# Feature-major instead of sample-major layout of the dot products' operand in a recommendation tower

### What is the reference?

```python
e = jnp.stack([tbl_0[ids[:, 0]], ..., tbl_26[ids[:, 26]]], axis=1)      # 2048 x 27 x 128
dot = jnp.einsum('bnd,bmd->bnm', e, e)
z = dot.reshape(2048, 27 * 27)[:, idx]                                  # the 351 pairs i < j
h = jnp.concatenate([z, dense_ctx], axis=1)
h = jnp.maximum(h @ W_top1 + b_top1, 0.0)                               # 367 -> 512
h = jnp.maximum(h @ W_top2 + b_top2, 0.0)                               # 512 -> 256
y = h @ W_top3                                                          # 256 -> 1
```

### What does the change do?

`eT` is laid out as features x samples instead of samples x features. The copies into it now read and write runs of 128 samples; before, they wrote the samples' 4 or 8 features next to each other and read them at a step. The matmuls of the dot products now read their 27 weights columns and their 27 moving columns at a step of 128 elements (512 bytes), where they read 27 adjacent elements before. Number, shape and order of all instructions stay.

```diff
-        eT = sb("eT", [128, TILE, FEATURES])
+        eT = sb("eT", [128, FEATURES, TILE])
...
-                nc.scalar.copy(eT[:, :, a:a + fs],
-                               turned[(NB * t + j) % 2][:, 0:fs * TILE].rearrange("p (f b) -> p b f", f=fs))\
+                nc.scalar.copy(eT[:, a:a + fs, :],
+                               turned[(NB * t + j) % 2][:, 0:fs * TILE].rearrange("p (f b) -> p f b", f=fs))\
                   .then_inc(turned_copied, 1)
...
-                nc.scalar.copy(eT[:, :, NG:FEATURES],
+                nc.scalar.copy(eT[:, NG:FEATURES, :],
                                pickedT[:, bass.ds(s % 2, 1), :, t * TILE:(t + 1) * TILE]
-                               .rearrange("p o f b -> p b (o f)")).then_inc(picked_placed, 1)
+                               .rearrange("p o f b -> p (o f) b")).then_inc(picked_placed, 1)
...
-                nc.vector.tensor_copy(eT[:, :, NG:FEATURES],
-                                      pickedT[:, WHOLE % 2, :, t * TILE:(t + 1) * TILE].rearrange("p f b -> p b f"))\
+                nc.vector.tensor_copy(eT[:, NG:FEATURES, :],
+                                      pickedT[:, WHOLE % 2, :, t * TILE:(t + 1) * TILE])\
                   .then_inc(picked_placed, 1)
...
-                        nc.vector.tensor_copy(eT[:, :, a:a + fs],
-                                              turned[1][:, 0:fs * TILE].rearrange("p (f b) -> p b f", f=fs))\
+                        nc.vector.tensor_copy(eT[:, a:a + fs, :],
+                                              turned[1][:, 0:fs * TILE].rearrange("p (f b) -> p f b", f=fs))\
                           .then_inc(vector_turned_copied, 1)
...
                         op = nc.tensor.matmul(dots[h][g * 32:g * 32 + FEATURES, q * FEATURES:(q + 1) * FEATURES],
-                                              eT[:, b, :], eT[:, b, :], start=True, stop=True, tile_position=(0, 32 * g))
+                                              eT[:, :, b], eT[:, :, b], start=True, stop=True, tile_position=(0, 32 * g))
```

### What did one profiled run look like?

The page is one execution under the profiler, slowest core; times in us unless marked ns, Lnnn a source line. Parts: engine busy times, 40 slices in busy tenths (PEclk is TensorE's granted clock), DMA queues, the critical chain, the costliest instruction groups (busy, mean ns, idle before and its releaser), DMA issues.

```text
span 430.2 us, 12214 instructions
## 1 busy us (share of the span) xinstructions
PE 340.5 (79%) x5208; PEld 235.8 (55%) x5208; DVE 182.8 (43%) x290; ACT 153.0 (36%) x230; POOL 300.3 (70%) x308
## 2 busy tenths in 40 slices
PE   1968964979889954998998899989995178889546
PEld 0645743757657541665673566756644135457446
DVE  3864943546955940364450862744511101212100
ACT  2342435262432611644442435444432113234212
POOL 5887877777777777777777777777777777776000
PEclk9995998697969995999999899999998579999787
DMA  4442642222222564222223642222236522445030
GB/s 119 151 141 72 166 122 57 52 57 54 56 57 52 142 177 120 58 52 58 55 55 105 193 146 57 52 58 52 57 84 190 153 55 57 113 128 108 15 69 0
DMA packets 43449, 38.35 MB, mean 89 GB/s; under 512 B 21349, under 2 KB 36052, under 8 KB 43392
## 3 DMA queue, kind: packets, MB, share of 16 engines
q0 software_dynamic: 9728, 19.94, 18.2%
q1 hardware_dynamic: 33366, 17.46, 14.8%
q10 hardware_dynamic: 306, 0.20, 0.2%
HBM read 28.72 MB, written 8.86 MB: 87 GB/s over the span
## 4 chain that ended last, share of the span: by engine, by line
PE 47%; DMA 14%; ACT 10%; POOL 10%; issue 9%; SPq 7%; DVE 1%; POOLq 0%; ACTq 0%
PE pick L564 12%; PE pick L565 10%; PE dots L587 10%; POOL rows L254 10%; PE layer L614 8%; DMA grams<-z 6%; SPq L308 4%; ACT eT L377 4%; PE turned L539 3%; DMA zT<-grams 2%; ACT eT L370 2%; DMA rows<-in_tbl,index 2%; DMA b2s<-in_b 2%; PE idb L548 2%; ACT z L408 2%
## 5 line engine op out<-in xcount | busy, mean ns | idle before, releaser
L254 POOL DMA_INDIRECT rows<-in_tbl,index x304 | 300.1, 987 | 95.5 <-issue 91.7
L488 DVE TENSOR_SCALAR onehot<-idb,row_of 125x512 fp32r<-125x512 f32 x192 | 130.0, 744 | 122.7 <-PE pick L565 98.8
L564 PE MATMUL pick<-onehot,hi 125*128 125x512 f32 x224 | 98.8, 441 | 1.4 <-DVE onehot L488 1.0
L565 PE MATMUL pick<-onehot,lo 125*128 125x512 f32 x224 | 94.4, 421 | 0.0
L587 PE MATMUL dots<-eT 128*27 128x27 f32 x4096 | 59.3, 196 | 20.0 <-issue 13.3
L587 PEld LDWEIGHTS dots<-eT 128*27 128x27 f32 x4096 | 48.2, 106 | 36.1 <-issue 31.2
L539 PE MATMUL turned<-ident,rows 128*128 128x128 f32 x304 | 45.4, 286 | 23.4 <-ACT eT L370 15.1
L564 PEld LDWEIGHTS pick<-onehot,hi 125*128 125x128 f32 x224 | 46.6, 208 | 20.3 <-issue 5.9
L614 PE MATMUL layer<-zT,w1s 125*128 125x512 f32 (+5 forms) x90 | 42.2, 613 | 18.1 <-DMA zT<-grams 16.6
L539 PEld LDWEIGHTS turned<-ident,rows 128*128 128x128 f32 x304 | 34.9, 144 | 39.3 <-issue 21.8
L565 PEld LDWEIGHTS pick<-onehot,lo 125*128 125x128 f32 x224 | 46.7, 208 | 9.4
(11 more groups left out here) (43 smaller groups left out, 155.0 us busy)
## 6 DMA issues: line engine op xcount, KB each, us to landing
grams<-z SPq DMA_DIRECT2D x12, 540.0 KB
rows<-in_tbl,index POOLq DMA_INDIRECT x304
z<-in_tbl SPq DMA_DIRECT2D x8, 500.0 KB
zT<-grams SPq DMA_DIRECT2D x9, 234.0 KB
last_grams<-z SPq DMA_DIRECT2D x4, 270.0 KB
last_grams<-z SPq DMA_DIRECT2D x8, 135.0 KB
w2s<-in_w SPq DMA_DIRECT2D x1, 512.0 KB
w1s<-in_w SPq DMA_DIRECT2D x2, 250.0 KB
```

The source lines that it names most:

```text
L254: pool.indirect_dma_start(rows[:, t % 2, a, :], None, tables[f], bass.IndirectOffsetOnAxis(ap=index[:, t, f:f + 1].bitcast(U32), axis=0),) ...
L488: nc.vector.tensor_scalar(onehot[:, i % RING, :], spread_out, row_of[:, i:i + 1], None, ALU.is_equal).then_inc(onehot_ready, 1)
L564: nc.tensor.matmul(bank[:, :], hi[:, part], onehot[:, i % RING, :], start=c == 0, stop=False)
L565: nc.tensor.matmul(bank[:, :], lo[:, part], onehot[:, i % RING, :], start=False, stop=c == CHUNKS[k] - 1).then_inc(onehot_used, 1)
```

### How long did it take before?

| | |
|---|---|
| median of 3 runs | 433.2 us (429.45 to 438.78) |
| profiled execution, its own time | 432.03 us |
| span of the profile | 430.2 us |
| PE busy | 340.5 us (79%) |
| PEld (weight loads) busy | 235.8 us (55%) |
| POOL busy | 300.3 us (70%) |
| DVE busy | 182.8 us (43%) |
| ACT busy | 153.0 us (36%) |
| granted TensorE clock, mean | 0.909 |
| first and last gather issued by POOL | 3.65 us, 395.15 us |

### What did the forecast say?

POOL's gathers and TensorE, nearly balanced, were taken to bound the kernel. 20 us of TensorE lag, 10 us of it free, plus 2 us of tail less 1 us for copies gave 430 + 11 = 441 us, range 429 to 490.

### Faster or slower?

New time over old: 1.045, so slower.

The changed kernel took 451.44 us (median of 4 runs, 449.38 to 454.33) against 431.87 us for the kernel before in the same comparison: a ratio of 1.045 with a 95% interval of 1.0392 to 1.0507. The span of its profiled execution is 447.6 us, against 430.2 us. All ratios use only executions within 1.5% of the fastest of their own kernel, so they can differ a little from the quotient of the medians.

What follows compares the result with a forecast made beforehand.

Steps and rivals of the forecast that it cites:

- The size of a half: TensorE's dot products of half a tile: if stepped reads halve its rate, about 3.3 us instead of 1.83 us.
- The shorter copies: Copies into `eT`: picked features about 0.9 us off each of 12, bankfuls 654 to about 590 ns; 1 to 1.5 us a tile.
- TensorE's lag at tile 13: TensorE's delay by tile 13: 3 us more a tile less 1.5 us given back, 13 x 1.5 = 20 us.
- The free 10 us: Tile 13's turns end near 362 us, tile 15's gathers begin near 372.6 us, so about 10 us of TensorE delay costs nothing.
- The start of the sum: The kernel's time before the change, taken as 430 us, to which 11 us were added to give 441 us.
- The tail: After POOL's gathers, some 34 us: about 2 us more for slower dot products, less 1 us for shorter copies.
- The reason for the slow read: Stepping through SBUF costs ScalarE nearly twice per element (1963 ns), VectorE much less (1284 ns); TensorE might fall to half rate.

### Why the forecast had the direction right and the size too small

The main cause: at a step of exactly 512 bytes, a half (the 64 dot products of half a tile of samples) takes 3.36 us on TensorE, where it took about 1.8 to 2.0 us with adjacent elements, and TensorE's own path sets the end. With 16 bytes of padding, so that the step is 528 bytes and no instruction changes, a half takes mostly 2.0 to 2.2 us and the kernel 432.63 us, a ratio of 0.9885 to the kernel before, against 1.045 with 512 bytes. With the stepped reads put into the old kernel alone, the ratio was 1.0656; with the new copies alone, 0.9929. And 1.62 us of other TensorE work ahead of each half, with adjacent reads, gave 1.0439.

**The size of a half: right.** The forecast took it that TensorE would fall to half its rate and a half would take 3.3 us. It took 3.36 us. By the end of tile 12 the dot products had kept TensorE busy for 86.0 us instead of 47.9 us, 38.1 us more, where the forecast had 13 times 3 us.

**The shorter copies: right in length, over-sized in worth.** The copy of the picked features went from 1963 to 1048 ns, that of a bankful (up to four turned features) from 654 to 586 ns. That they would be worth little while POOL's stream of gathers sets the end was right too: alone they gave 0.7%. But the forecast let them give 1.5 us a tile back to TensorE, 19.5 us by tile 13. TensorE's waits ahead of turns for copies into the operand array fell by only 4.3 us in the whole run, from 15.1 to 10.8 us. The two kernels with stepped reads, with the old copies and with the new ones, had ratios of 1.0656 and 1.045; that difference is some 9 us or 0.6 us a tile, an estimate from the two ratios. Also, VectorE's copy of the picked features went from 1284 to 678 ns, so stepping cost it the same factor of 1.9 as ScalarE, and not much less, as the forecast read it.

**TensorE's lag at tile 13: 20 us forecast, 14.5 us measured.** The turns of tile 13 (TensorE's transposes of its gathered rows) ended at 362.17 us before (361.24 + 0.93 us) and at 376.67 us after. The kernel before, then the changed one:

```profile
361.24 0.93 PE L539 MATMUL turned<-ident,rows 128*128 128x128 f32 x7
...
375.74 0.93 PE L539 MATMUL turned<-ident,rows 128*128 128x128 f32 x7
```

Of the 38.1 us that the dot products took longer, 23.6 us had been saved elsewhere by then. The forecast had 19.5 us saved, but all of it by the copies. That the two lie near each other is luck: gaps ahead of dot products that are put down to issue shrank by 3.8 us, TensorE's other matmuls took 6.9 us less, at a mean granted clock of 0.94 instead of 0.91 over that stretch, and waits for the layers' input and for gathered rows fell by 2.3 and 2.0 us.

**The free 10 us: this step failed.** The forecast saw that the gathers of tile 15 begin 10 us after the turns of tile 13 that they need, and took 10 us off TensorE's lag. That is how late TensorE may be before POOL has to wait, and it never came to that: in the changed kernel POOL waited for TensorE not once. But TensorE's work does not have to go over POOL to reach the end. Its own slack was to be read from its own waits, and at the last tile it had next to none. The kernel before, TensorE's timeline (in brackets the idle time before the instruction and its releaser):

```profile
392.20 1.89 PE L614 MATMUL layer<-h,w2s 128*128 128x256 f32 x8
393.93 1.89 PE L614 MATMUL pick<-h,w2s 128*128 128x256 f32 x8
395.66 0.60 PE L539 MATMUL turned<-ident,rows 128*128 128x128 f32 x4
396.38 1.02 PE L614 MATMUL idb<-h,w3s 128*1 128x256 f32 x4
397.85 0.55 PE L539 MATMUL turned<-ident,rows 128*128 128x128 f32 x3 [0.44 <-DMA rows<-in_tbl,index]
```

The last gathered rows made TensorE wait 0.44 us. Between tile 13's turns and the last of tile 15's it had the dot products of two tiles and two rounds of layers to do, and did them without any other pause for gathered rows. The same place in the changed kernel:

```profile
412.51 0.60 PE L539 MATMUL turned<-ident,rows 128*128 128x128 f32 x4
413.24 1.02 PE L614 MATMUL idb<-h,w3s 128*1 128x256 f32 x4
414.19 0.55 PE L539 MATMUL turned<-ident,rows 128*128 128x128 f32 x3
```

The wait is gone, and the last turn starts 16.3 us later: the 14.5 us of tile 13 are all still there, and 1.8 us more. None of the 10 us was free.

**The start of the sum.** The forecast added its 11 us to 430 us, the span of the profile, and gave the sum as the kernel's time, though the median time was 433.2 us. Span against span, 11 us were forecast and 17.4 us measured. The forecast's sum without the 10 us is 430 + 20 + 1 = 451 us of span against 447.6 us measured. That it comes so near is partly luck, since 20 us stood for 14.5.

**The tail: right in the sum, by luck.** The forecast had 2 us more for the last dot products and 1 us less for the copies. From the start of the last turn to the end, the kernel before took 32.35 us and the changed one 33.41 us, 1.1 us more. But from the start of the last tile's dot products to their end it was 7.4 us before (399.09 to 406.49) and 7.85 us after (415.44 to 423.29), so the first term was over-sized. Before, 4.4 us of that were gaps put down to issue (2.39 and 2.01 us); the slower matmuls run in what were gaps.

**Where the 17.4 us of span come from.** TensorE's busy time rose from 340.5 to 378.8 us, by 38.3 us. The dot products took 46.5 us more (59.3 to 105.8) and everything else on TensorE 8.2 us less. Most of the latter are the matmuls that pick features, 441 to 426 ns and 421 to 408 ns in the mean; the mean granted clock over the run was 0.939 instead of 0.909. From 76 to 80 us of the changed kernel, after TensorE had waited 2.23 us for a copy, the granted clock was 0.50, the lower of its two levels (1.2 GHz), and such a matmul took 0.63 us; at 1.00 (2.4 GHz) it took 0.39 us. TensorE's idle time fell from 89.7 to 68.8 us, by 20.9 us, and 38.3 - 20.9 = 17.4. Of the waits, those for issue ahead of dot products fell from 13.3 to 4.9 us, for copies into the operand array ahead of turns from 15.1 to 10.8 us, for gathered rows from 7.8 to 5.4 us and for the layers' input from 16.6 to 14.3 us.

**The stretched neighbours: not foreseen, and not the cause.** Beside the halves, ScalarE's copy from PSUM took 3.1 us and more instead of 0.59 us, VectorE's one-hots 1077 ns on average over the run instead of 744, and most gathers 1.1 to 1.8 us instead of 0.94. POOL's last gather began 15.4 us late, 15.3 us of it because the gathers took longer (315.4 us in sum instead of 300.1), which looks like the explanation. It isn't: with TensorE's time added by other matmuls and no neighbour stretched (gathers at 978 ns) the last gather began only 7.8 us late and the kernel still took 452.64 us, and with 32 gathers taken out of the change it took 452.01 us instead of 451.44. TensorE did not wait longer for the other two either: for one-hots 2.6 us before and after, and for the held copy 0.3 us before and after. The added matmuls were 1.62 us a half, about 0.1 us more than the step costs, some 3 us over 32 halves, so a share of that size for the neighbours is not ruled out.

**The reason for the slow read: only half right.** The forecast reasoned from ScalarE, which paid nearly twice per element for a step, and took the step as such for the cause. That copy read at 2048 bytes, a multiple of 512, and also wrote in short pieces, so it could not tell the two apart. A step of 528 bytes is a step too, and costs some 0.2 us a half. The page "SBUF — State Buffer" of the Trainium skill says, in its section "Door 1: The DMA port swizzle (why `[64,N]` ≈ `[32,N]`)", that consecutive accesses are at full rate within a line of 16 bytes and that each new line costs a penalty. That rule treats 512 and 528 bytes alike; here they measured 3.36 and about 2.0 us, so such a penalty could account for the last 0.2 us but not for the rest. That 512 bytes makes the columns collide in one part of the memory is a reading that fits both numbers and the stretched neighbours, and no run shows it. Only these two steps were tried; which part of the memory it would be, and whether the weights or the moving columns are slow, stays open.

### What carries over to other kernels?

Before a matmul operand is read at a step, look at the step in bytes: 512 bytes between fp32 columns cost 4.5% here, and four elements of padding a row took that loss away (ratio 0.9885). How late an engine may be is read from that engine's own waits where its last inputs arrive (0.44 us here), and not from how early it finishes for somebody else alone (10 us). When two streams are nearly balanced, a late last gather doesn't say which of them sets the end; one run that lengthens the one without touching the other tells them apart. It should add few long instructions: 52 more short dot products a half brought 46 us of issue gaps of their own.

### What did the runs show of the hardware?

- TensorE reading weights and moving columns of 27 fp32 elements, 64 products: 3.36 us at a step of 512 bytes; 1.99 and 2.13 us at 528 bytes in two halves; 1.83 us adjacent, all at a granted clock of 1.00 in these stretches. The halves between 100 and 325 us that ran alone and without a break took 3.32 to 3.38 us, 1.99 to 2.45 us and 1.74 to 2.07 us.
- While TensorE reads at the 512 byte step, work of other engines beside it stalls: a ScalarE copy of 128x512 from PSUM to SBUF took 3.10 and 3.18 us and ended with the half, against 0.59 us; in the mean over all 28 it was 2599 ns against 586. At 528 bytes it was 590 ns. The page "SBUF — State Buffer" of the Trainium skill says in "Who interferes with whom": "PE and ACT never wait on anyone." The trace of the changed kernel shows otherwise for ScalarE, and the measurement decides.
- ScalarE took 1963 ns for a copy of 1024 elements that read SBUF at a step of 2048 bytes and wrote pieces of 8 elements, and 1048 ns for one that read and wrote runs of 128; VectorE 1284 and 678 ns.
- With 116 short dot products a half in place of 64, TensorE's idle time without a releaser in the dot products rose from 15.4 to 61.5 us, with single gaps up to 5.8 us, and the kernel took 514.43 us.
